# Layer-norm shifts on GpSimd, and layer 0's bias added by VectorE and GpSimd instead of two matmuls

**Profile.** One profiled execution on the slowest core, in us unless ns is written; L12 is line 12 of the kernel. 1 busy time (PEld: TensorE's weight loads), 2 busy tenths in 40 slices (PEclk: granted clock), 3 DMA queues, 4 the chain that ended last, 5 costly groups with the idle time before them and its releaser, 6 DMA issues.

```text
span 1589.7 us, 33271 instructions
## 1 busy us (share of the span) xinstructions
PE 1510.3 (95%) x11164; PEld 1420.1 (89%) x11164; DVE 1276.4 (80%) x4431; ACT 1068.8 (67%) x2695; POOL 637.1 (40%) x1164
## 2 busy tenths in 40 slices
PE   3699999999999999999999999999999999999984
PEld 3689999999999999999999999999999999999974
DVE  3578888888888888888888888888888888888862
ACT  2467677676777767767677676776776767777652
POOL 1234344344444434434434443443443444444331
PEclk9899999999999999999999999999999999999996
DMA  3110110111111011011011101101101111110000
GB/s 142 34 34 31 48 41 31 47 48 35 37 48 41 31 48 41 31 48 46 27 46 48 41 31 48 41 32 47 41 32 47 48 36 36 48 41 21 21 14 14
DMA packets 29257, 64.40 MB, mean 41 GB/s; under 512 B 3360, under 2 KB 11808, under 8 KB 29088
## 3 DMA queue, kind: packets, MB, share of 16 engines
q1 hardware_dynamic: 29088, 62.28, 11.6%
HBM read 45.49 MB, written 16.78 MB: 39 GB/s over the span
## 4 chain that ended last, share of the span: by engine, by line
PE 62%; DVE 23%; issue 7%; ACT 6%; DMA 0%; POOL 0%; POOLq 0%; SPq 0%; ACTq 0%; DVEq 0%
PE psum L341 14%; PE psum L342 14%; PE psum L343 14%; PE psum L375 6%; PE psum L493 4%; DVE shift L869 4%; PE psum L458 4%; ACT normed L625 3%; DVE yp L1012 3%; DVE ph_lo L808 3%; ACT h3T_hi L596 2%; DVE w_soft L1060 2%; DVE x L1068 2%; DVE w_nmax L1052 2%; DVE alpha L953 2%
## 5 line engine op out<-in xcount | busy, mean ns | idle before, releaser
L341 PE MATMUL psum<-wk_hi,h0T_hi 128*128 128x256 f32 (+1 forms) x768 | 229.4, 299 | 15.7 <-DVE h0T_lo L808 14.8
L342 PE MATMUL psum<-wk_lo,h0T_hi 128*128 128x256 f32 (+1 forms) x768 | 218.9, 285 | 0.0
L343 PE MATMUL psum<-wk_hi,h0T_lo 128*128 128x256 f32 (+1 forms) x768 | 218.6, 285 | 0.0
L1156 POOL TENSOR_TENSOR rstd<-var_eps,minus_half 128x2 f32<-128x2 f32 x256 | 177.6, 694 | 20.0
L625 ACT ACTIVATE normed<-x,shift,rstd 128x256 f32<-128x256 f32 x256 | 139.8, 597 | 50.2 <-DVE shift L869 50.2
L341 PEld LDWEIGHTS psum<-wk_hi,h0T_hi 128*128 128x128 f32 x768 | 146.8, 191 | 17.4 <-DVE h0T_lo L808 16.1
L1151 POOL TENSOR_TENSOR var_eps<-moments,eps_ln 128x2 f32<-128x2 f32 x256 | 50.4, 197 | 266.7 <-DVE moments L860 266.7
L341 PE MATMUL psum<-w_hi,h3T_hi 128*128 128x256 f32 x512 | 150.7, 294 | 5.5 <-DVE h3T_lo L808 3.6
L1213 POOL TENSOR_TENSOR x<-x_relu,x 128x512 f32<-128x512 f32 x64 | 82.0, 1282 | 182.2 <-ACT x_relu L770 182.2
L341 PE MATMUL psum<-w_hi,rT_hi 128*128 128x256 f32 x512 | 155.0, 303 | 0.0
L375 PE MATMUL psum<-ident,normed 128*128 128x128 f32 x768 | 121.1, 281 | 28.8 <-ACT normed L625 28.7
(11 more groups left out here) (153 smaller groups left out, 5318.3 us busy)
## 6 DMA issues: line engine op xcount, KB each, us to landing
pair_in<-in_pairs SPq DMA_DIRECT2D x64, 512.0 KB, 3.6
out_x<-x SPq DMA_DIRECT2D x64, 256.0 KB, 2.0
aT_late<-in_pairs SPq DMA_DIRECT2D x64, 128.0 KB, 3.5
x<-in_w SPq DMA_DIRECT2D x2, 512.0 KB, 9.2
wk_f<-in_wk SPq DMA_DIRECT2D x1, 770.0 KB, 6.8
w_f<-in_w SPq DMA_DIRECT2D x1, 512.0 KB, 8.6
v_sb<-in_wqkv SPq DMA_DIRECT2D x1, 384.0 KB, 9.6
wv<-in_wv SPq DMA_DIRECT2D x1, 256.0 KB, 3.7
```

The costliest lines, as they stand in the source:

```text
L341: pe.matmul(dst, lh, rh, start=first, stop=False)
L342: pe.matmul(dst, lh, rl, start=False, stop=False)
L343: last = pe.matmul(dst, ll, rh, start=False, stop=n == len(terms) - 1)
L1156: pool.tensor_tensor(rstd[layer][:], var_eps[layer][:], minus_half[:], ALU.pow)\
```

**Timings so far.**

| what | value |
| --- | --- |
| time, median of three | 1589.91 us |
| the profiled execution, its own time | 1591.46 us |
| its span in the trace | 1589.7 us |
| PE (TensorE matmul) busy | 1510.3 us (95%) |
| PEld (weight load) busy | 1420.1 us (89%) |
| DVE (VectorE) busy | 1276.4 us (80%) |
| ACT (ScalarE) busy | 1068.8 us (67%) |
| POOL (GpSimd) busy | 637.1 us (40%) |
| chain that ended last | PE 62%, DVE 23%, issue 7%, ACT 6% |
| DMA queue of the kernel | 11.6% of 16 engines |

**Reference program.**

```python
h = maximum(layernorm(x), 0)              # rows of 256: (x - mean) * rstd
# layer 0: diffusion over a learned transition matrix, K = 3 hops
e = leaky_relu(sj + si + ab, 0.2)
transition = A * exp(e) / (rowsum(A * exp(e)) + 1e-12)
H = 0; Xk = h
for k in range(3):
    H = H + Xk @ Wk[k] + bk[k]
    Xk = transition @ Xk
x = x + relu(H)
# layer 1: hypergraph convolution, 256 -> 512 -> 256, with a norm between
# layer 2: node weights from softmax of masked q.k sums, times v
# layer 3: relu(concat(h, (A @ h) / deg) @ W.T)
```

**Change tried.** The shift of each norm moves from VectorE to GpSimd: GpSimd makes `mean_neg` = -mean ahead of rstd and multiplies the two. The two bias matmuls of layer 0 go. In their place, with b the sum of the three bias rows, GpSimd makes `xb` = x + b, VectorE makes `x1_gain` = max(y0, -b) and then x1 = `x1_gain` + `xb`; this is the same as max(y0 + b, 0) + x. The order of work in a step changes on all four compute engines. Before the pipeline starts the bias rows are summed and negated on VectorE.

```diff
...
@@ -331,12 +338,9 @@
         @block.tensor
         def _(pe):
-            def product(dst, terms, bias=None):
+            def product(dst, terms):
                 first = True
-                if bias is not None:
-                    pe.matmul(dst, ones_r[:], bias, start=True, stop=False)
-                    first = False
                 for n, (lh, ll, rh, rl) in enumerate(terms):
                     pe.matmul(dst, lh, rh, start=first, stop=False)
                     pe.matmul(dst, lh, rl, start=False, stop=False)
@@ -440,11 +444,8 @@
             def y0(s, k, g):
                 if s.on(k):
                     pe.wait_ge(y1_done, s.n(k))
-                    if not s.past(k + 1):
-                        pe.wait_ge(weights_done, BK)
                     last = product(y0_ps[:, g], times(h0T, g, wk, slice(0, D))
-                                   + [(tT_hi[:, g], tT_lo[:, g], y1_hi[:, g], y1_lo[:, g])],
-                                   bk_r[:])
+                                   + [(tT_hi[:, g], tT_lo[:, g], y1_hi[:, g], y1_lo[:, g])])
                     if g == G - 1:
                         last.then_inc(y0_ready, 1)
@@ -531,6 +532,7 @@
             def turn_h3(s, k):
                 if s.on(k):
                     pe.wait_ge(normed_done[3], s.n(k))
+                    pe.wait_ge(x2_done, s.n(1))
                     blocks(h3T_ps, of_pair(normed[3])).then_inc(h3T_ready, 1)
             def zb(s, k, g):
@@ -554,36 +556,36 @@
             def step(s):
                 qkv(s, 2, 1)
+                output(s, 3, 1)
                 y2(s, -1, 0)
-                y2(s, -1, 1)
-                output(s, 3, 1)
                 mean_k(s, 2, 0)
                 mean_k(s, 2, 1)
-                score_rows(s, -1)
+                y2(s, -1, 1)
                 propagate(s, 0, 0)
                 propagate(s, 0, 1)
                 weight_rows(s, 2)
                 conv2(s, 1, 0)
+                score_rows(s, -1)
+                conv2(s, 1, 1)
                 gram(s, -1)
-                conv2(s, 1, 1)
                 conv1(s, 0, 0)
                 propagate2(s, 1, 0)
+                turn_h0(s, -2)
+                propagate2(s, 1, 1)
                 turn_t(s, -1)
-                propagate2(s, 1, 1)
                 conv1(s, 0, 1)
-                turn_r(s, 0, 0)
                 y1(s, -1, 0)
                 turn_h3(s, 2)
+                turn_r(s, 0, 0)
                 y1(s, -1, 1)
                 turn_r(s, 0, 1)
-                turn_h0(s, -2)
                 zb(s, 2, 0)
                 zb(s, 2, 1)
+                y0(s, -1, 0)
                 turn_h2(s, 1)
-                y0(s, -1, 0)
                 y0(s, -1, 1)
+                output(s, 2, 0)
                 qkv(s, 1, 0)
-                output(s, 2, 0)
             prepare_l0()
             pe.wait_ge(consts, 8)
...
@@ -774,28 +774,28 @@
             def step(s):
                 qkv_part(s, 2)
                 norm1(s, 0)
+                out_relu(s, 3)
+                aT_part(s, 1)
                 y2_part(s, -1)
-                out_relu(s, 3)
+                ph_part(s, 0)
+                weight_exp(s, 2)
                 leaky_scores(s, -1)
-                ph_part(s, 0)
                 score_exp(s, -1)
-                weight_exp(s, 2)
                 norm0(s, -2)
                 gm_part(s, -1)
                 tT_part(s, -1)
                 r_relu(s, 0, 0)
                 norm3(s, 2)
+                h3T_part(s, 2)
                 r_relu(s, 0, 1)
-                h3T_part(s, 2)
                 rT_part(s, 0, 0)
                 y1_part(s, -1)
                 norm2(s, 1)
                 rT_part(s, 0, 1)
-                aT_part(s, 1)
+                zb_part(s, 2)
                 h2T_part(s, 1)
-                zb_part(s, 2)
+                h0T_part(s, -2)
                 r_squares(s, 0)
-                h0T_part(s, -2)
             prepare_l0()
             steps(act, step, {-1: prepare_bias, 1: prepare_l1})
@@ -827,8 +827,12 @@
                 rest(wk_lo[:], wk_f[:], wk_hi[:]).then_inc(weights_done, 1)
             def prepare_bias():
-                dve.wait_ge(weights_hi, BK)
-                rest(bk_r[32:64, :], bk_f[32:64, :], bk_r[32:64, :]).then_inc(weights_done, 1)
+                dve.wait_ge(bk_loaded, 16)
+                dve.tensor_tensor(bk_two[:], bk_f[:, 0], bk_f[:, 1], ALU.add).then_inc(bk_two_done, 1)
+                dve.wait_ge(bk_two_done, 1)
+                dve.tensor_tensor(bk_rows[:], bk_two[:], bk_f[:, 2], ALU.add).then_inc(bk_rows_done, 1)
+                dve.wait_ge(bk_rows_done, 1)
+                dve.tensor_scalar(bk_neg[:], bk_rows[:], -1.0, None, ALU.mult).then_inc(bk_neg_done, 1)
                 dve.wait_ge(weights_hi, W1)
                 rest(w1_lo[:], w1_f, w1_hi[:]).then_inc(weights_done, 1)
                 dve.wait_ge(w2_loaded, 16)
@@ -849,33 +853,25 @@
                 dve.wait_ge(weights_hi, W3)
                 rest(w3_lo[:], w3_f, w3_hi[:]).then_inc(weights_done, 1)
-            def norm_stats(layer, src, count):
-
+            def norm_stats(s, k, layer, src):
+
+                count = s.n(k)
                 for g in range(G):
                     last = dve.bn_stats(stats[layer][:, g], src[:, g])
                 last.then_inc(stats_done[layer], 1)
                 dve.wait_ge(stats_done[layer], count)
+                if s.past(k + 1):
+                    dve.wait_ge(shift_done[layer], s.n(k + 1))
                 dve.memset(held[:], 0.0)
                 for g in range(G):
                     last = dve.bn_aggr(moments[layer][:, g], stats[layer][:, g])
                 last.then_inc(moments_done[layer], 1)
-            def norm_shift(s, k, layer):
-
-                if s.on(k):
-                    scale, ready = (rstd_deg, rstd_deg_done) if layer == 3 else (rstd[layer], rstd_done[layer])
-                    dve.wait_ge(moments_done[layer], s.n(k))
-                    dve.wait_ge(ready, s.n(k))
-                    dve.scalar_tensor_tensor(out=shift[layer][:], in0=moments[layer][:, :, 0], scalar=-1.0,
-                                             in1=scale[:], op0=ALU.mult, op1=ALU.mult)\
-                       .then_inc(shift_done[layer], 1)
-
-
             def stats0(s, k):
                 if s.on(k):
                     x4_slot = s.slot(k, SLOTS)
                     dve.wait_ge(pair_loaded[x4_slot], s.loads(k))
-                    norm_stats(0, x_in[:, x4_slot], s.n(k))
+                    norm_stats(s, k, 0, x_in[:, x4_slot])
             def degrees(s, k):
                 if s.on(k):
@@ -969,20 +965,28 @@
                     dve.wait_ge(y1_hi_done, s.n(k))
                     rest(y1_lo[:], y1_ps, y1_hi[:]).then_inc(y1_done, 1)
+            def gain1(s, k):
+
+                if s.on(k):
+                    dve.wait_ge(y0_ready, s.n(k))
+                    if not s.past(k + 1):
+                        dve.wait_ge(bk_neg_done, 1)
+                    dve.tensor_tensor(x1_gain[:], y0_ps, bk_neg[:].unsqueeze(1).broadcast_to([N, G, D]), ALU.max)\
+                       .then_inc(x1_gain_done, 1)
+
             def sum1(s, k):
                 if s.on(k):
-                    dve.wait_ge(y0_ready, s.n(k))
+                    dve.wait_ge(x1_gain_done, s.n(k))
+                    dve.wait_ge(xb_done, s.n(k))
                     if s.past(k + 1):
                         dve.wait_ge(x1b_done, s.n(k + 1))
-                    dve.scalar_tensor_tensor(out=x1[:], in0=y0_ps, scalar=0.0,
-                                             in1=x_in[:, s.slot(k, SLOTS)],
-                                             op0=ALU.max, op1=ALU.add).then_inc(x1_done, 1)
+                    dve.tensor_tensor(x1[:], x1_gain[:], xb[:], ALU.add).then_inc(x1_done, 1)
             def stats1(s, k):
                 if s.on(k):
                     dve.wait_ge(x1_done, s.n(k))
-                    norm_stats(1, x1, s.n(k))
+                    norm_stats(s, k, 1, x1)
             def ph_rest(s, k):
                 if s.on(k):
...
@@ -1095,37 +1099,34 @@
                 stats1(s, 0)
                 h0T_rest(s, -1)
                 incidence(s, -1)
-                norm_shift(s, -2, 0)
-                norm_shift(s, 0, 1)
                 edge_sizes(s, -1)
+                weights(s, 2)
                 scores(s, -1)
                 stats0(s, -3)
-                weights(s, 2)
+                weight_max(s, 2)
+                y2_rest(s, -1)
+                ph_rest(s, 0)
                 degrees(s, 2)
-                y2_rest(s, -1)
-                weight_max(s, 2)
-                ph_rest(s, 0)
+                softmax(s, 2)
+                sum3(s, 2)
                 alphas(s, -1)
+                yp_whole(s, 1)
                 row_sums(s, -1)
-                softmax(s, 2)
+                stats3(s, 2)
                 node_sizes(s, -1)
-                sum3(s, 2)
-                yp_whole(s, 1)
-                stats3(s, 2)
                 r_scaled(s, 0, 0)
```

(82 more changed lines are left out.)

**After the run.** The kernel now needs 3.7% less time.

The changed kernel takes 1532.68 us (median of four runs, 1529.85 to 1533.61) against 1590.83 us for the kernel before beside it: ratio 0.9631, 95% interval 0.9615 to 0.9648. That is 58.15 us, or 0.91 us for each of 64 pairs. The profiled execution has a span of 1530.7 us.

What follows compares the result with a forecast made beforehand. TensorE was taken to bound the kernel. Removed matmuls -15, one more switch +6, half of the old waits -28 and new waits +16 summed to -21 us, so 1569 us, range 1552 to 1585.

Steps and rivals of the forecast that it cites:

- What bounds the kernel: From 800 to 1200 us TensorE sets the pace, busy 395.95 of 400 us; left to win are matmul slots and two short waits.
- The removed matmuls, 15 us: On TensorE, two bias matmuls per pair go, each a 0.12 us slot from start to start, over 64 pairs: -15 us.
- The switch between kinds of matmul: On TensorE, split-precision matmuls fall into eight blocks instead of seven: one more switch of 0.09 us per pair, +6 us.
- Half of the old waits, 28 us: TensorE's new order covers half of the 0.87 us per pair of waits for yp and normed: -28 us.
- New waits, 16 us back: Likely new TensorE waits, as scores are turned later and x1 needs another VectorE pass: about +16 us.
- VectorE is relieved: Four shifts of 0.45 us leave VectorE and one full-width pass of about 0.7 us comes.
- neither VectorE nor GpSimd binds by its sum: VectorE is relieved; GpSimd gets eight tiny operations and a 1.29 us addition, staying near half busy; neither should bind.
- The way to slower: Longer chains (scores to transition, y0 to x1 to normed) end after TensorE arrives: 45 us of waits, about 1626 us; slower 0.11.

**Why the prediction was wrong in size.**

The prediction said faster, 1569 us, 1552 to 1585 us. The kernel took 1532.68 us: right in direction, 36 us off, and below the range.

**Main cause of the outcome.** About three quarters of the 58 us are not arithmetic saved. They come from two tiny VectorE instructions that were held by GpSimd: their records ended together with a long GpSimd operation, several times later than the work needs. Layer 2's shift and the softmax weight w_soft each read two SBUF operands of two numbers per partition. In mid-run layer 2's shift ended each time with GpSimd's full-width addition x1b (1.29 us), and over the run it took 0.97 us on average instead of 0.15; w_soft ended with GpSimd's multiply for the transition matrix and took 0.61 instead of 0.16. Behind them `normed` (the rows out of the layer norm) and `yp` (the operand of the second propagation) were late, and TensorE, busy for all the rest, waited. Two lines were moved in the kernel before so that the overlaps are gone, GpSimd's two residual additions to the end of its step and `node_sizes` ahead of `softmax` on VectorE. With all matmuls and shifts where they were, this gave 1549.8 us, 41 of the 58 us. Another 15 us are the two bias matmuls: with them kept, the changed kernel takes 1547.5 us. In the changed kernel layer 2's shift is not held because GpSimd makes it itself, ahead of x1b, and w_soft because VectorE's new order makes it 2.5 us before the multiply starts.

**What bounds the kernel: right.** The prediction took TensorE for the engine that sets the pace. It was busy for 99% of mid-run (395.95 of 400 us) at full granted clock, and what was won on it was won in the end: 0.91 us per step for 64 pairs are the 58 us.

**The removed matmuls, 15 us: right in this order.** 14.84 us were measured. The way to price them, from start to start (0.12 us) and not by duration (0.36 and 0.28 us), was what made it right. The switch between kinds of matmul, put at +6 us, is part of a remainder of about +3 us.

**Half of the old waits, 28 us: the first step that failed.** TensorE waited for yp and for layer 2's normed, and both waits went entirely. Their slots shrank by 0.72 us per pair (0.32 and 0.06 at the one, 0.24 and 0.10 at the other), 46 us. The prediction said that the new order of TensorE would cover about half of them. That order was not needed: the two moved lines left it alone and closed nearly all. Nor is it enough. In the new order with all shifts on VectorE, layer 3's moved one line up, and layer 2's shift held for 1.30 us by x1b, TensorE no longer waited for layer 2's normed, as the prediction had reasoned; it waited 0.7 us per pair for the low part of y1, which stood behind the held shift, and the kernel took 1600.1 us. With x1b made to wait for that shift it took 1549.8 us. Whether the new order would hide a held w_soft was not measured. The prediction never asked why normed and yp were late.

**New waits, 16 us back: the second step that failed.** The prediction took them for likely, as the scores are turned later and x1 needs another pass. None came: the trace of the changed kernel has no wait of TensorE between 800 and 1000 us. The measured sum is -15 + 3 - 46 + 0 = -58 us, where the prediction had -15 + 6 - 28 + 16 = -21. The two failed steps are 34 us of the difference.

**VectorE is relieved, and neither VectorE nor GpSimd binds by its sum: true and misleading.** The four shifts were priced at 0.45 us each, the mean of a group that has three of them per step: two of 0.15 us and one of 0.99 in mid-run. The fourth, layer 3's, takes 0.15 too. The held one was in the profile: in the chain that ended last in the kernel before, the shift's line had 4% of the span, and in it stands one piece of 0.99 or 1.00 us per step. A sum of busy times can't show this.

**The way to slower was real.** It said that the longer chains would end after TensorE arrives. Parts of the change taken alone do just that. With only the new order the kernel took 1593.4 us, as layer 3's shift stood behind 0.87 us of other VectorE work and TensorE, there earlier than before, waited for it. With the shifts moved and the matmuls removed but the old order kept it took 1566.6 us, against 1561.5 us for the moved shifts alone: nothing was gained, as the extra VectorE pass made TensorE wait 0.32 us per pair for the low part of h0T and the two matmuls saved 0.24. So the parts don't add up one by one: the order hides the extra pass, and the shifts on GpSimd are what lets the order work without further care. They aren't the only way: with the new order, all shifts on VectorE, layer 3's one line earlier and x1b made to wait for layer 2's, the kernel took 1549.8 us, against 1547.5 us with the shifts on GpSimd (both with the bias matmuls).

**What stays open.** The kernel with only the shifts moved took 1561.5 us, some 6 us less than the one with only the additions moved (1568.1 us), at nearly equal periods in mid-run. In the profiled executions the spans are 1564.5 and 1566.9 us, and the last four steps, where the pipeline runs empty, took 86.5 and 88.9 us, about the same 2.4 us. Why they differ there is open. The rest of the 6 us is less than the distance between executions of one kernel (6.3 and 6.5 us).

**What to carry to other kernels.**

When the bounding engine waits for a small instruction, look at that instruction's durations one by one before pricing anything: a minimum of 0.15 us and a mean of 0.45 us for equal work mean that some of them are held up, and an end that coincides with another engine's, step after step, tells by whom. Then the gain is the wait behind the held instruction, and moving one line, or one more wait on the engine off the critical path, may bring it. Price parts of a change in the order in which they will run: two matmuls turned into passes of VectorE and GpSimd were worth 15 us in one order and nothing in another.

**What the runs showed of the hardware.**

In these traces a VectorE instruction with two SBUF operands did not finish beside a long GpSimd operation (256 or 512 numbers per partition) that had started first. In all eleven steps of the kernel before from 780 to 1040 us, w_soft ended within 0.02 us of GpSimd's multiply, and layer 2's shift within 0.02 us of x1b; with the new order and the shift started together with x1b it took 1.30 us, all of x1b's 1.29. The hold stands in the record as a longer duration, with no idle time or wait beside it. VectorE instructions with a PSUM operand (the low parts of rT, 0.68 us) or one SBUF operand (the two statistics instructions beside GpSimd's last addition in the changed kernel, 0.74 us together) took their usual time beside such GpSimd work. The Trainium skill, "SBUF — State Buffer", section "SBUF: two separate sides", states this rule: the port pair that the two engines share is an exclusive lock, taken also by a DVE op "with two SBUF inputs (only against a GpSimd op that reads SBUF)", and who comes second waits for the whole instruction. The traces agree, and show that two numbers per partition are enough to be caught.

It works the other way too. In the run with only the new order, VectorE's low part of aT (two SBUF operands) could come first. In 37 of the 64 steps it was still running when x1b started, and x1b took 1.47 to 1.49 us; in the others it was done and x1b took its 1.26 to 1.30. VectorE and GpSimd timelines:

```profile
837.30 0.45 DVE L809 TENSOR_TENSOR aT_lo<-aT_late,aT_hi 128x256 fp32r<-128x256 f32 x1
```

```profile
837.43 1.48 POOL L1202 TENSOR_TENSOR x1b<-x,b_rows 128x512 f32<-128x512 f32 x1
```

Not every GpSimd operation holds VectorE for its length: beside the tiny power for rstd (0.69 us by the record), layer 3's shift in the run with only the new order and the low part of aT in the kernel before kept their 0.15 and 0.41 us.
